# Residual sum and norm of the second attention moved into its rounds, group 0 ahead of the rest

## The edit

For layer 0 `moe` ends with the loads of the experts' outputs; sum, statistics, norm, turn and copy are now in `window_stage`. There VectorE does group 0 in full, then the sums and statistics of groups 1 to 3, and waits for one root over these twelve tiles, which ScalarE takes after take_v(2). Tiles 0 to 3 are turned ahead; tile 4 is normalized after the first softmax, and from then on each round w normalizes tile w+5 at its end, and turns and copies tile w+4. Ahead of the rounds values(2) and scores(1) change places, and 18 products that nobody reads follow scores(1).

```diff
-def moe(c, tag, experts, NT, capacity, then_of, loads=None):
+def moe(c, tag, experts, NT, capacity, gate, y_loaded, then_of=None, loads=None):
...
-        then = then_of(s)
+        then = then_of(s) if then_of else None
         xn_stored, logits_done = (c.sem(f"{n}{tag}") for n in ("xn_stored", "logits_done"))
-        y_loaded = [c.sem(f"y_loaded{tag}{n}") for n in range(I // then.group)]
         yg = c.XN
...
-            for n in range(I // then.group):
-                part = slice(n * then.group, (n + 1) * then.group)
+            for n in range(I // GROUP):
+                part = slice(n * GROUP, (n + 1) * GROUP)
                 sp.dma_start(yg[:, part, :], rows(y_dram)[:, part, :]).then_inc(y_loaded[n], 16)
-            if isinstance(then, Store):
+            if then:
                 then.sync(sp)
 
...
             route.vector(v, logits_done, gate, source, inv)
             experts.await_weights(v)
             ffn.vector(v)
-            for n in range(I // then.group):
-                v.wait_ge(y_loaded[n], 16)
-                for i in range(n * then.group, (n + 1) * then.group):
-                    if capacity:
-                        ins = v.scalar_tensor_tensor(c.X[:, i, :], yg[:, i, :], gate[:, i:i + 1], c.X[:, i, :],
-                                                     ALU.mult, ALU.add)
-                    else:
+            if then:
+                for n in range(I // GROUP):
+                    v.wait_ge(y_loaded[n], 16)
+                    for i in range(n * GROUP, (n + 1) * GROUP):
                         ins = v.tensor_tensor(c.X[:, i, :], c.X[:, i, :], yg[:, i, :], ALU.add)
-                if isinstance(then, Store):
                     ins.then_inc(then.final, 1)
-                else:
-                    ch.link(ins)
-                    for i in range(n * then.group, (n + 1) * then.group):
-                        ins = c.statistics(v, i)
-                    ch.link(ins)
-                    then.vector(v, n)
 
 
...
-def window_stage(c, WT, bias, experts):
+def window_stage(c, WT, bias, experts, gate, y_loaded):
...
         PTs = c.sb("PTs", [P, NJ, P], F32, scope)
+        mv = c.sb("mv1", [P, I, 2], F32, scope)
+        rstd = c.sb("rstd1", [P, I], F32, scope)
+        var_ready, std_ready, xn_ready, xn_turned, xn_taken = (
+            c.sem(f"wa_{n}") for n in ("var_ready", "std_ready", "xn_ready", "xn_turned", "xn_taken"))
...
         block = scope.enter_context(nc.Block())
         S, QK, Y, O, TP = 0, 3, 4, 5, 6
+        XN_BANK = (Y, TP, TP + 1, O)
...
 
         @block.tensor
         def _(pe):
+            def turn_xn(i):
+                at = 0 if i < 3 else 2 * P
+                pe.wait_ge(xn_ready, i + 1)
+                if i > 3:
+                    pe.wait_ge(o_taken, i - 4)
+                for hf in range(2):
+                    ins = pe.transpose(c.ps[0:HALF, XN_BANK[min(i, 3)], at + hf * P:at + (hf + 1) * P],
+                                       c.XN[:, i, hf * HALF:(hf + 1) * HALF], c.ident[:, :])
+                ins.then_inc(xn_turned, 1)
+
             def project(w):
                 tok = slice(w * P, (w + 1) * P)
+                pe.wait_ge(xn_taken, w + 1)
                 if w:
                     pe.wait_ge(qk_taken, w)
...
             def values(w):
                 if w:
                     pe.wait_ge(v_taken, w)
+                else:
+                    pe.wait_ge(xn_taken, 3)
                 if w >= 3:
                     pe.wait_ge(pt_ready, w - 2)
...
                 pe.wait_ge(v_taken, w + 1)
+                pe.wait_ge(xn_taken, min(w + 5, NP))
...
                 ins.then_inc(y_done, 1)
 
             pe.wait_ge(c.window_loaded, 16 * 5)
+            for i in range(4):
+                turn_xn(i)
             project(0)
             values(0)
             project(1)
             scores(0)
             values(1)
             project(2)
+            values(2)
             scores(1)
-            values(2)
+            for n in range(18):
+                pe.matmul(c.ps[:, Y, 2 * P:3 * P], c.ident[:, :], c.ident[:, :], start=True, stop=True)
             for w in range(NP):
                 if w + 3 < NP:
                     project(w + 3)
                 if w:
                     out_project(w - 1)
+                if w + 4 < NP:
+                    turn_xn(w + 4)
                 turn(w)
                 if w + 2 < NP:
...
 
         @block.scalar
         def _(a):
+            def take_xn(i):
+                at = 0 if i < 3 else 2 * P
+                a.wait_ge(xn_turned, i + 1)
+                src = c.ps[0:HALF, XN_BANK[min(i, 3)], at:at + 2 * P].rearrange("c (f p) -> c f p", f=2)
+                dst = c.tT[0:HALF, :, i * P:(i + 1) * P].rearrange("c f (w r k) -> c f r w k", w=2, k=WS)
+                for hf in range(2):
+                    ins = a.copy(dst[:, hf], src[:, hf, :].rearrange("c (r w k) -> c r w k", w=2, k=WS))
+                ins.then_inc(xn_taken, 1)
+
+            def root(n, part):
+                a.wait_ge(var_ready, n)
+                a.activation(rstd[:, part], rstd[:, part], ACT.Sqrt).then_inc(std_ready, 1)
+
             def take_qk(w):
                 r = w % 2
...
                                  c.ps[0:HALF, O, hf * P:(hf + 1) * P].rearrange("c (w r k) -> c w r k", w=2, k=WS))
                 ins.then_inc(o_taken, 1)
 
+            root(1, slice(0, GROUP))
+            for i in range(4):
+                take_xn(i)
             take_qk(0)
             take_v(0)
             take_qk(1)
             take_v(1)
-            exp(0)
             take_qk(2)
             take_v(2)
+            root(2, slice(GROUP, I))
+            exp(0)
             for w in range(NP):
                 if w:
                     take_o(w - 1)
+                if w + 4 < NP:
+                    take_xn(w + 4)
                 if w + 1 < NP:
                     exp(w + 1)
...
 
+            def combine(n):
+                group = range(n * GROUP, (n + 1) * GROUP)
+                v.wait_ge(y_loaded[n], 16)
+                for i in group:
+                    ins = v.scalar_tensor_tensor(c.X[:, i, :], c.XN[:, i, :], gate[:, i:i + 1], c.X[:, i, :], ALU.mult, ALU.add)
+                ch.link(ins)
+                for i in group:
+                    ins = c.statistics(v, i)
+                ch.link(ins)
+                for i in group:
+                    ins = v.bn_aggr(mv[:, i, :], c.stats[:, i, :])
+                ch.mark(ins)
+
+            def spread_of(n, part):
+                ch.wait(ch.n)
+                v.tensor_scalar(rstd[:, part], mv[:, part, 1], 1e-6, None, ALU.add).then_inc(var_ready, 1)
+                v.wait_ge(std_ready, n)
+                ch.link(v.reciprocal(rstd[:, part], rstd[:, part]))
+
+            def norm(i):
+                v.tensor_scalar(c.XN[:, i, :], c.X[:, i, :], mv[:, i, 0:1], rstd[:, i:i + 1],
+                                ALU.subtract, ALU.mult).then_inc(xn_ready, 1)
+
+            combine(0)
+            spread_of(1, slice(0, GROUP))
+            for i in range(4):
+                norm(i)
+            for n in range(1, I // GROUP):
+                combine(n)
+            spread_of(2, slice(GROUP, I))
             soft(0)
             total(0)
+            norm(4)
             soft(1)
             for w in range(NP):
                 if w + 1 < NP:
...
                     c.statistics(v, w - 2)
                 if w + 2 < NP:
                     soft(w + 2)
+                if w + 5 < NP:
+                    norm(w + 5)
             add_y(NP - 1)
             v.wait_ge(y_taken, NP)
...
             scan_stage(c, MT, NN, RT, Wo, first, coords, L1_conv_rel_pos_bias, picks, raw, bias)
         with ExitStack() as s3:
             WT = c.sb("WT", [HALF + 1, 4, 2, D], F32, s3)
-            moe(c, "a", first, NT0, True,
-                lambda scope: Norm(c, scope, "1", 1e-6, windowed=True, group=GROUP),
-                lambda sp: window_loads(sp, c, WT, (L1_conv_Wq, L1_conv_Wk, L1_conv_Wv, L1_conv_Wo_w), L1_conv_Wo_b))
-            window_stage(c, WT, bias, second)
-        moe(c, "b", second, NT1, False, lambda scope: Store(c, scope, out, GROUP))
+            gate = c.sb("gate", [P, I], F32, s3)
+            ya_loaded, yb_loaded = ([c.sem(f"y_loaded{tag}{n}") for n in range(I // GROUP)] for tag in "ab")
+            moe(c, "a", first, NT0, True, gate, ya_loaded,
+                loads=lambda sp: window_loads(sp, c, WT, (L1_conv_Wq, L1_conv_Wk, L1_conv_Wv, L1_conv_Wo_w), L1_conv_Wo_b))
+            window_stage(c, WT, bias, second, gate, ya_loaded)
+        moe(c, "b", second, NT1, False, None, yb_loaded, lambda scope: Store(c, scope, out, GROUP))
```

More of the change, by code:

```diff
@@ L1198, in moe @@
     with ExitStack() as s:
-        gate = c.sb(f"gate{tag}", [P, I], F32, s)
         inv, source = (c.sb(f"{n}{tag}", [P, NT], I32, s) for n in ("inv", "source"))
@@ L1244, in _ @@
             ffn.tensor(pe)
-            then.tensor(pe)
+            if then:
+                then.tensor(pe)
```

(3 more changed lines are left out.)

## The computation

```python
x = x + _L0_conv_ref(_ln_c(x), ...)            # chunked delta rule
t = _to_tokens(x)
t = t + _L0_ffn_ref(_ln_t(t), ...)             # 8 experts, one per token, gate * expert output
x = _from_tokens(t, x)
x = x + _L1_conv_ref(_ln_c(x), ...)            # attention in windows of 8x8, 12 heads
t = _to_tokens(x)
t = t + _L1_ffn_ref(_ln_t(t), ...)             # 8 experts, one per token

def _ln_c(v, eps=1e-06):
    m = jnp.mean(v, axis=1, keepdims=True)
    s = jnp.var(v, axis=1, keepdims=True)
    return (v - m) / jnp.sqrt(s + eps)

# in _L1_conv_ref, xw being x in windows of 64 tokens
q, k, v = (proj(Wq), proj(Wk), proj(Wv))
attn = jnp.einsum('bhwnld,bhwnmd->bhwnlm', q, k) / SCALE + bias
p = jax.nn.softmax(attn, axis=-1)
o = jnp.einsum('bhwnlm,bhwnmd->bhwnld', p, v)
return jnp.einsum('bchw,oc->bohw', o, Wo_w) + Wo_b[None, :, None, None]
```

## The kernel as it stood

| what | value |
|---|---|
| time, median of 3 runs | 740.2 us (736.84 to 740.37) |
| time of the profiled execution | 736.25 us |
| its span | 734.4 us |
| busy share: PE, PEld, DVE, ACT, POOL | 77%, 68%, 43%, 36%, 28% |
| mean granted TensorE clock | 0.79 of full speed |

### Profiler output for the unedited kernel

How to read it: one execution, slowest core, us unless ns; L and a number is a source line. 1 busy time by engine, 2 the same in 40 slices (tenths; PEclk the granted TensorE clock), 3 DMA queues, 4 the chain that set the end, 5 groups by cost and what they waited for, 6 DMA issues and landing times. The chain is left out here.

```text
span 734.4 us, 30012 instructions
## 1 busy us (share of the span) xinstructions
PE 565.2 (77%) x13364; PEld 496.5 (68%) x13364; DVE 314.7 (43%) x832; ACT 266.5 (36%) x606; POOL 207.4 (28%) x266
## 2 busy tenths in 40 slices
PE   4995830068997988975999926999985779999983
PEld 3773630058886966644999915888873469999972
DVE  5444779024655534435111154578885331111102
ACT  4233421013443443230322223566653234444422
POOL 5235560001114760012333210122323023443320
PEclk9997875558997555556999965599995569999996
DMA  4000110300004683030111023950000211111105
GB/s 119 2 0 14 42 41 0 86 4 1 0 0 159 241 208 83 2 120 23 34 38 44 28 97 78 276 215 2 2 2 15 74 29 33 44 39 43 40 28 172
DMA packets 32173, 45.49 MB, mean 62 GB/s; under 512 B 4723, under 2 KB 25460, under 8 KB 32100
## 3 DMA queue, kind: packets, MB, share of 16 engines
q1 hardware_dynamic: 25044, 35.19, 16.2%
q0 software_dynamic: 4768, 7.87, 3.9%
q10 hardware_dynamic: 2288, 1.40, 0.7%
HBM read 30.46 MB, written 10.32 MB: 56 GB/s over the span
## 5 line engine op out<-in xcount | busy, mean ns | idle before, releaser
L1099 PE MATMUL ps<-xTb,w1sb 96*128 96x128 f32 (+1 forms) x552 | 67.0, 278 | 0.0
L1099 PEld LDWEIGHTS ps<-xTb,w1sb 96*128 96x128 f32 (+1 forms) x552 | 65.1, 195 | 0.0
L546 PE MATMUL ps<-KV,Xp 32*32 32x32 f32 x1632 | 19.4, 203 | 51.2 <-DVE Xp L645 50.2
L546 PEld LDWEIGHTS ps<-KV,Xp 32*32 32x32 f32 x1632 | 17.7, 115 | 55.2 <-issue 55.2
L156 PE MATMUL ps<-ident,XN 128*96 128x128 f32 x96 | 28.0, 430 | 28.5 <-DVE XN L130 28.5
L1109 PE MATMUL ps<-W,hTb 128*128 x276 | 48.5, 326 | 0.0
L1179 DVE TENSOR_TENSOR yob<-ps,b2b 128x192 f32<-128x192 f32 x23 | 8.2, 358 | 93.5 <-PE ps L1109 93.5
L1456 POOL TENSOR_TENSOR sc<-sc,wsm 128x768 f32<-128x768 f32 x16 | 23.6, 1473 | 78.0 <-DVE wsm L1542 78.0
L1099 PE MATMUL ps<-xTa,W 97*128 97x128 f32 (+1 forms) x384 | 45.5, 274 | 0.0
L1109 PEld LDWEIGHTS ps<-W,hTb 128*128 128x128 f32 x276 | 44.4, 190 | 0.0
L1099 PEld LDWEIGHTS ps<-xTa,W 97*128 97x128 f32 (+1 forms) x384 | 44.2, 191 | 0.0
(11 more groups left out here) (283 smaller groups left out, 1296.5 us busy)
## 6 DMA issues: line engine op xcount, KB each, us to landing
W<-in_L_ffn_w SPq DMA_DIRECT2D x32, 576.0 KB, 18.1
A<-row SPq DMA_DIRECT2D x16, 102.0 KB
tT<-in_x SPq DMA_DIRECT2D x16, 96.0 KB, 3.7
b2b<-in_L_ffn_b SPq DMA_DIRECT2D x2, 768.0 KB, 17.4
y_a<-zeros SPq DMA_DIRECT2D x1, 1536.0 KB
xn_a<-XN SPq DMA_DIRECT2D x4, 384.0 KB, 2.5
XN<-y_a SPq DMA_DIRECT2D x4, 384.0 KB, 4.4
xn_b<-XN SPq DMA_DIRECT2D x4, 384.0 KB, 2.5
```

The costliest lines, as they stand in the source:

```text
L546: ins = pe.matmul(out[sl(r), h], Xp[sl(r), s, slot(h), :, :].rearrange("p e m -> p (e m)"), kv[sl(r), s, :, h, :], start=True, stop=True)
L1099: ins = pe.matmul(c.ps[:, self.H_BANK + 2 * s + f // 3, (f % 3) * P:(f % 3 + 1) * P], w1, self.xT[0:K, s, hf, :], start=(hf == 0), stop=(h ...
```

## Forecast, written ahead of the run

The prediction took TensorE, ScalarE and VectorE together to bound the second attention, at 5.66 us a round. From 740.2 us it took 6 for the earlier start and added 22 for longer rounds: 756 us, between 740 and 778.

## Timing with the edit

Change in run time: +1.8%.

The changed kernel takes 751.1 us (median of 4 runs, 750.5 to 753.7), against 738.7 us for the kernel before in the same comparison: a ratio of 1.0176, with a 95% interval of 1.0135 to 1.0216. It is slower by 12.5 us.

What follows compares the result with a forecast made beforehand.

Steps and rivals of the forecast that it cites:

- The longer round: Rounds 0 to 11: turn and copy before exp close a ScalarE-TensorE loop, 7.55 us against 5.66, adding 21 to 23 us.
- The half clock in the rounds: TensorE, waiting more each round, may get half clock (project 3.70 instead of 1.99 us): time well above 756 us.
- The early start: Ahead of the rounds: first projection starts about 15 us sooner, but only 6 us of that reach the first softmax.
- Its first step: Start of the attention stage: the first projection moves from 452.03 to about 437.2, up by about 15 us.
- so 6 us are left: First softmax, 462.03 before: take_v(2) ends near 454.5, table change and root bring it to about 456, gaining 6 us.
- The idle products: Products nobody reads, ahead of the rounds: they cost nothing if they end before turn(0).
- The other side: In the rounds: turn and copy fit existing waits, only the earlier start counts, about 734 us; chance of faster 0.10.

## Looking back

### Why the prediction was right in direction and in total, and missed two terms

**The main cause.** The changed kernel is slower because in twelve rounds ScalarE copies the newly turned tile of the norm ahead of its exp, its copies of q and k and its copy of the turned softmax. ScalarE takes its work in order, TensorE turns that tile only after project and out_project, and TensorE then needs the softmax copy for its values. So the round became one chain through both engines, 7.28 us instead of 5.66. With that copy alone put behind the softmax copy, and all the added work kept, the round took 5.88 us and the kernel 730.0 us, 21 us less than the changed kernel's 751.1 and 8.6 us less than the 738.6 us of the kernel before. With the copy behind exp only, the round took 6.55 us and the kernel 738.3 us: the round fell by 0.73 us, and exp takes 0.74. So ScalarE's work behind that copy is what lengthens the round. This ends at 5.88 us, where the softmax copy waits 0.42 us for TensorE's turn and no longer for ScalarE's own work; the 0.22 us over the old 5.66 are about what TensorE takes to turn the tile of the norm (486.42 to 486.64).

**The longer round** was forecast in this way, as a loop of 7.55 us, 1.9 us more than before. It measured 7.28, 1.62 more. The sum was 0.27 too large: from the start of exp to the next project it took over 4.37 us from the old round, and the changed round needs 4.06 (487.16 to 491.22): of the 0.31 less, 0.20 is a wait of ScalarE for the turn of the softmax, which is done by then. Over the eleven rounds behind the first softmax copy this is 17.8 us, where 21 to 23 were forecast for eleven or twelve.

**The half clock in the rounds** was named as a danger and left out of the sum. Three of twelve rounds began with a project of about 3.3 us instead of 1.99 and took about 8.94 us: 5.0 us in all, in one trace. Five products that nobody reads, put where TensorE waits 1.76 us in each round, held the granted clock at 1.00 in the traced execution and took the kernel to 743.9 us. There the stretch from the first copy of a turned softmax to the stage behind was 106.6 us (459.83 to 566.46), 17.7 more than before, which is the chain alone. The Trainium skill, TensorE: Matmul & The Clock Gate, section "HAM oscillation — how this bites in real kernels", tells of the clock being cut again and again when bursts of products alternate with waits for a DMA; the trace agrees in kind, here with waits of 1.76 us for ScalarE: three half-clock projects in twelve rounds, and none once the waits were filled. So the waits that the chain makes cost twice here, once as time and once through the clock. How often the half clock comes is not fixed: without the 18 products ahead of the rounds, in the longest of four executions, it stood at the start of seven of these twelve rounds.

**The early start** was the term that missed most: 6 us were forecast, 13.7 measured. Its first step held about: counted from the load, the first project moved up by 15.3 us (24.7 to 9.3). The step that failed is "so 6 us are left": the forecast let the three projections ahead of the rounds run as slowly as before (3.7 us each) and put a table change ahead of the first softmax. In the trace the second and third project take 1.96 and 1.99 us, and take_v(2) ends 11.8 us after the first project starts (441.40 to 453.21), against 18.3 us before, of which the forecast took off 1; 5.5 us of the miss are here. And the root starts right behind that copy, at 453.23, and takes 0.21 us: exp(0) now comes after it, so the table of the first root is still loaded. The load that exp needs, 1.28 us at 453.46, falls into VectorE's softmax, where nobody waits for it. The first softmax begins 0.5 us behind take_v(2), where the forecast had 1.5, another 1.0 us. The Trainium skill, ScalarE: Activation LUTs, section "What ACT_TABLE_LOAD costs", gives about 1283 ns for one load and about 2.66 us in all for every switch to another set. The loads here last 1.28 us, and before the change exp starts at 465.42, 0.01 us behind the end of its load (464.13 plus 1.28), so the trace shows 1.28 us for a switch and not 2.66; where the order of work spares the switch there is none.

The remaining 1.2 us of the miss are 0.5 in the start and 0.7 from the first softmax to the first copy of its turned result. The 5.5 us are mostly the clock, and that the change brought the clock up early is not shown: in the longest execution without the 18 products, whose program is the same up to there, the second and third project took 3.73 us, and the first softmax came 26.9 us after the load (431.60 to 458.47), 7.8 earlier than the 34.7 before. There a gain of 7.8 us stands against the 6 forecast.

**The idle products** were to cost nothing if they ended before the turn of the first softmax. They did end before it, at 461.33 against 463.14. But that softmax was ready at about 460.4, and its turn stands behind a project that started only when they had ended. Without them the copy of that turned softmax came 9.9 us after the first softmax instruction and not 11.6, so they held it up by about 1.7 us; yet the kernel took 756.2 us without them (753.4 without the longest of the four executions), no less than with them.

**The sum.** In one trace of each kernel the attention stage gives -13.7 for the start, +17.8 for the chain and +5.0 for the half clock, together +9.1, and +8.6 measured. The forecast -6 and +22 gave +16, and 756 us against 751.1 measured: the gain was too small by 7.7 us, and the loss came out about right only because the chain, sized 4 us too large, stood in for the 5 us of half clock that the sum left out.

**Why the two traces differ by 15.3 us and the stage by 8.6.** The changed kernel's trace is 4.7 us late when the stage begins and loses 2.0 us behind it, in stretches whose instructions are the same. From 80 to 100 us TensorE was granted 0.96 before and 0.76 in the changed kernel:

```profile
80.00:100.00 20.00, 18.20 (x1094) 14.92 (x1092) 18.35 (x56) 10.92 (x30) 15.55 (x25) 0.96 0.21 54
```

```profile
80.00:100.00 20.00, 19.09 (x975) 15.26 (x962) 15.06 (x45) 10.43 (x30) 12.96 (x21) 0.76 0.17 44
```

This is no effect of the change: in five traces of kernels that are the same up to there, the stage began between 426.8 and 432.1 us. Behind the stage the five took between 170.0 and 173.1 us, the kernel before 171.1; in two of the five, the changed kernel among them, the last load of the experts' outputs takes 6.0 to 6.2 us of the chain that ended last, in the three others 3.1 to 3.2, as before the change (3.2). One trace is one execution. The medians differ by 12.5 us, about 4 more than the stage, and whether these 4 us are such differences or something outside the stage is not settled.

**The other side**, that turn and copy fit into waits that the rounds already have, was named with 734 us. It is what the order with the copy behind the softmax copy makes of the change: 730.0 us. The work did fit, but for 0.22 us a round; its place in ScalarE's program did not.

### What to carry to other kernels

When work of an earlier stage is folded into the rounds of a later one, add it up along the order of each engine, not by engine's idle time: put a copy that waits for another engine's late step behind everything that this engine already has ready. Check the loop through two engines from one project to the next; here a copy of 0.43 us, set three places too early, cost 1.4 us a round. And a new wait of TensorE in every round may cost a second time through the clock, so look at the granted clock of the rounds, not at that of the span.

### What the runs showed of the hardware that was not expected

- In most traces of the new order the clock went up much earlier: the second project of the stage, 446.25 us into the span and about 7 us after TensorE's first work of the stage, is at 1.96 us, and at full clock in three of the four other traces of kernels that are the same up to there; before the change the fourth one, 17.5 us behind the first, was still at 3.73. In the longest execution without the 18 products the first five projects were at half clock. What sets the moment isn't settled by these runs.
- A wait of 1.76 us in a round of 7.28 went with half clock in three of twelve rounds, and in another execution, without the 18 products, in seven of twelve. With waits of 1.03 us in a round of 6.55, when the copy stood behind exp, no project of a round was at half clock in the one execution traced.
